# A decoder's local attention in blocks of 32 queries and 64 keys, with norms by ScalarE's root

## The diff under test

Scores are made for blocks of 32 queries and 64 keys, all 16 heads in one piece, into one PSUM slot of 16 times 64 columns: 64 products of 64 x 32 weights and 64 columns in place of 32 of 64 x 64 and 96. The mask is written by eight products of 512 columns in place of eight of 384. The weights of the softmax are transposed in pairs of heads, 16 transposes in place of 32; the two heads of a pair lie in the two halves of the partitions, and so the output is made by 64 products of 64 x 64 and 32 columns in place of 32 of 96 x 64 and 64, spread over both halves of rows and of columns. The values are put in place for this by eight transfers in place of three, with the columns of the value and output weights laid out anew on the host. The maximum, the subtraction, the exponential and the copy of the transposes are one instruction each over 1024 columns. The square sum is clamped by a maximum over pairs with a constant, then a reciprocal on VectorE and a root on ScalarE take the place of the power on GpSimd; GpSimd applies all norms. PSUM slots are given by the expected time of release, and the table of times is another, with the last piece at 27678 in place of 23753.

```diff
+
+
+class Slots:
+
+
+    def __init__(self, n):
+        self.last, self.until, self.place, self.prev = [None] * n, [-1e9] * n, {}, {}
+
+    def take(self, use, until):
+        i = self.until.index(min(self.until))
+        self.place[use], self.prev[use] = i, self.last[i]
+        self.last[i], self.until[i] = use, until
+
+    def slot(self, use):
+        return self.place[use]
+
+    def before(self, use):
+        return self.prev[use]
...
+    SS, SC = [sb([128, 32]) for _ in range(3)], [sb([128, 32, 2]) for _ in range(3)]
...
-    V = [sb([96, 2, 1024]) for _ in range(2)]
-    PP = [sb([128, 16, 96]) for _ in range(3)]
-    VN = [sb([128, 1024]) for _ in range(2)]
-    PT = sb([96, 16, 128])
+    PP = [sb([128, 16, 64]) for _ in range(3)]
+    VN = [sb([128, 1024]) for _ in range(3)]
+    VW = [sb([128, 3, 512]) for _ in range(2)]
+    PT = [sb([128, 1024]) for _ in range(2)]
     OT = [sb([128, 8, 128]) for _ in range(2)]
     SM = [sb([128, 3, 16]) for _ in range(3)]
     FB = [(stats(C), sb([128, 2]), sb([128, 2, 128]), sb([128, 2, 128]), sb([128, 3, 256])) for _ in range(NF)]
 
...
+    freed = {"sh": S.xs, "q0": S.ro_q, "q1": S.ro_k, "t0": S.qT, "t1": S.kT, "s0": S.sub, "p": S.PT, "v": S.vn, "o": S.oT,
+             "wo": S.xxa, "ft": S.fzT, "fg": S.fge, "fa": S.fgm, "fo": S.xxf}
+    frees = {"sh": "xs", "q0": "ro0", "q1": "ro1", "t0": "qT", "t1": "kT", "s0": "mx", "p": "PT", "v": "vn", "o": "oT",
+             "wo": "xxa", "ft": "fzT", "fg": "fge", "fa": "fgm", "fo": "xxf"}
+    bufs = Slots(4)
     for piece, l, k in order:
-        if piece in ("q0", "q1", "t0", "t1", "s0", "s1", "p0", "p1", "v", "o", "wo"):
-            bufs.take((piece, l * NT + k))
-        if piece in ("sh", "ft", "fg", "fa", "fo"):
-            bufs.take((piece, l * NB + k))
-    freed = {"sh": S.xs, "q0": S.ro_q, "q1": S.ro_k, "t0": S.qT, "t1": S.kT, "s0": S.sub0, "s1": S.sub1, "p0": S.pT0,
-             "p1": S.pT1, "v": S.vn, "o": S.oT, "wo": S.xxa, "ft": S.fzT, "fg": S.fge, "fa": S.fgm, "fo": S.xxf}
+        if piece in frees and piece in TILE:
+            bufs.take((piece, l * NT + k), 1000 * (l * NT + k) + TILE[frees[piece]])
+        if piece in frees and piece in BATCH:
+            bufs.take((piece, l * NB + k), 1000 * (l * NT + 2 * k) + BATCH[frees[piece]])
...
+            if piece == "s0":
+                pe.wait_ge(*S.qT.at(n + 1))
+                pe.wait_ge(*S.kT.at(n + 1))
+                pe.wait_ge(*S.halo.at(n + 1))
+                p = claim("s0", n)
+                for blk in range(4):
+                    for bank in range(2):
+                        half = slice(64 * bank, 64 * bank + 64)
+                        pe.matmul(p[32 * blk:32 * blk + 32, 512 * bank:512 * bank + 512].rearrange("p (c k) -> p c k", c=8),
+                                  identb[half, 64 * bank:64 * bank + 32], bc(maskd[half, 1 if k % 2 or blk else 0, :], 1, 8),
+                                  start=True, stop=False, skip_group_check=True)
             if piece in ("s0", "s1"):
                 g = int(piece[1])
-                if g == 0:
-                    pe.wait_ge(*S.qT.at(n + 1))
-                    pe.wait_ge(*S.kT.at(n + 1))
-                    pe.wait_ge(*S.halo.at(n + 1))
-                qT, kT, p = QT[n % 2], KT[n % NKT], claim(piece, n)
-                for blk in range(2):
-                    for bank in range(2):
-                        half = slice(64 * bank, 64 * bank + 64)
-                        pe.matmul(p[64 * blk:64 * blk + 64, 512 * bank:512 * bank + 384], identb[half, half],
-                                  maskd[half, 1 if k % 2 or blk else 0, :], start=True, stop=False, skip_group_check=True)
-                for j in range(4):
-                    for blk in range(2):
+                qT, kT, p = QT[n % 2], KT[n % NKT], ps("s0", n)
+                for c in range(4 * g, 4 * g + 4):
+                    for blk in range(4):
                         for bank in range(2):
-                            rows = slice(64 * bank, 64 * bank + 64)
-                            i = pe.matmul(p[64 * blk:64 * blk + 64, 512 * bank + 96 * j:512 * bank + 96 * j + 96],
-                                          qT[rows, 4 * g + j, 64 * blk:64 * blk + 64],
-                                          kT[rows, 4 * g + j, 64 * blk:64 * blk + 96],
+                            half = slice(64 * bank, 64 * bank + 64)
+                            i = pe.matmul(p[32 * blk:32 * blk + 32, 512 * bank + 64 * c:512 * bank + 64 * c + 64],
+                                          qT[half, c, 32 * blk:32 * blk + 32], kT[half, c, 32 * blk:32 * blk + 64],
                                           start=False, stop=False, skip_group_check=True)
-                i.then_inc(*s_ps[g].up())
-            if piece in ("p0", "p1"):
-                g = int(piece[1])
+                if g:
+                    i.then_inc(*S.s_ps.up())
+            if piece == "p":
                 pe.wait_ge(*S.pn.at(n + 1))
-                p, P = claim(piece, n), PP[n % 3]
-                for j in range(8):
-                    for blk in range(2):
-                        half = slice(64 * blk, 64 * blk + 64)
-                        i = pe.transpose(p[0:96, 512 * blk + 64 * j:512 * blk + 64 * j + 64], P[half, 8 * g + j, :],
+                p, P = claim("p", n), PP[n % 3].rearrange("p x k -> p (x k)")
+                for c in range(8):
+                    for rows in range(2):
+                        half = slice(64 * rows, 64 * rows + 64)
+                        i = pe.transpose(p[:, 512 * rows + 64 * c:512 * rows + 64 * c + 64], P[half, 128 * c:128 * c + 128],
                                          ident[half, half])
-                i.then_inc(*p_ps[g].up())
+                i.then_inc(*S.p_ps.up())
...
             if piece == "o":
-                pe.wait_ge(*S.pT0.at(n + 1))
-                pe.wait_ge(*S.pT1.at(n + 1))
-                pe.wait_ge(*(S.v1 if n % 2 else S.v0).at(48 * (n // 2 + 1)))
-                p, v = claim("o", n), V[n % 2]
-                for h in range(16):
-                    for blk in range(2):
-                        i = pe.matmul(p[64 * (h % 2):64 * (h % 2) + 64, 128 * (h // 2) + 64 * blk:128 * (h // 2) + 64 * blk + 64],
-                                      v[:, blk, 64 * h:64 * h + 64],
-                                      PT[:, 8 * (h // 8) + 4 * (h % 2) + (h % 8) // 2, 64 * blk:64 * blk + 64],
-                                      start=True, stop=True, skip_group_check=True)
+                pe.wait_ge(*S.PT.at(n + 1))
+                pe.wait_ge(*s_v[n % 2].at(128 * (n // 2 + 1)))
+                p, pT, vn, vw = claim("o", n), PT[n % 2], VN[n % 3], VW[n % 2]
+                for e in range(4):
+                    for blk in range(4):
+                        for c in (2 * e, 2 * e + 1):
+                            for u in range(2):
+                                half = slice(64 * u, 64 * u + 64)
+                                if blk == (1, 3)[u]:
+                                    v = vn[half, 512 * u + 64 * c:512 * u + 64 * c + 64]
+                                else:
+                                    v = vw[half, ((0, 0, 1, 2), (0, 1, 2, 2))[u][blk], 64 * c:64 * c + 64]
+                                q0 = 512 * (blk // 2) + 64 * c + 32 * (blk % 2)
+                                i = pe.matmul(p[64 * (c % 2):64 * (c % 2) + 64, 512 * u + 128 * e + 32 * blk:512 * u + 128 * e + 32 * blk + 32],
+                                              v, pT[half, q0:q0 + 32], start=True, stop=True, skip_group_check=True)
                 i.then_inc(*S.o_ps.up())
...
-            if piece in ("ex0", "ex1"):
-                g = int(piece[2])
-                P = PP[n % 3][:, 8 * g:8 * g + 8, :]
-                act.wait_ge(*sub[g].at(n + 1))
-                if g == 0:
-                    act.wait_ge(*S.rs.at(n + 1))
-                    for x in range(8):
-                        h = 2 * (x % 4) + x // 4
-                        i = act.activation(P[:, x, :], P[:, x, :], ACT.Exp, scale=SS[n % 3][:, h:h + 1])
-                    i.then_inc(*S.ex0.up())
-                else:
-                    act.activation(P, P, ACT.Exp).then_inc(*S.ex1.up())
-            if piece in ("pT0", "pT1"):
-                g = int(piece[2])
-                if n and g == 0:
-                    act.wait_ge(*S.o_ps.at(n))
-                act.wait_ge(*p_ps[g].at(n + 1))
-                act.activation(PT[:, 8 * g:8 * g + 8, :].rearrange("p h (b q) -> p b h q", b=2),
-                               ps(f"p{g}", n)[0:96, :].rearrange("p (b h q) -> p b h q", b=2, h=8), ACT.Copy).then_inc(*pT[g].up())
+            if piece == "rt":
+                act.wait_ge(*S.ssum.at(n + 1))
+                act.activation(SS[n % 3], SS[n % 3], ACT.Sqrt).then_inc(*S.rt.up())
+            if piece == "ex":
+                P = PP[n % 3]
+                act.wait_ge(*S.sub.at(n + 1))
```

(161 more changed lines are left out.)

1 line of the change is left out of this document (removed), and 7 rows, old and new, of the table TILE.

## The program it belongs to

```python
def l2norm(t):
    return t / jnp.maximum(jnp.linalg.norm(t, axis=-1, keepdims=True), 1e-12)

def local_attention(q, k, v):
    b, h, n, d = q.shape
    w = WINDOW                                   # 32
    nw = n // w
    ...
    bk2, bv2 = (look(bk), look(bv))              # the block before and the block itself: 64 keys
    ...
    mask = (it < jb) | (it > jb + w) | (jb == -1)
    sim = jnp.einsum('bhwie,bhwje->bhwij', bq, bk2) * QK_SCALE
    sim = jnp.where(mask, -jnp.finfo(sim.dtype).max, sim)
    attn = jax.nn.softmax(sim, -1)
    out = jnp.einsum('bhwij,bhwje->bhwie', attn, bv2)
    return out.reshape(b, h, n, d)

def attn_layer(x, Wqkv, qs, ksc, Wo):
    q, k, v = jnp.split(x @ Wqkv, 3, -1)
    ...
    q = l2norm(q) * qs
    k = l2norm(k) * ksc
    q = q * cos * scale + rotate_half(q) * sin * scale
    k = k * cos * inv + rotate_half(k) * sin * inv
    out = local_attention(q, k, v)
    return out.transpose(0, 2, 1, 3).reshape(b, n, INNER) @ Wo

for i in range(DEPTH):                           # 6
    x = attn_layer(shift_tokens(x), ...) + x
    x = ffn_layer(shift_tokens(x), ...) + x
```

## Baseline

| | |
|---|---|
| time, median of 3 (lowest to highest) | 4593.17 us (4592.66 to 4599.94) |
| span of the profiled execution | 4596.8 us |
| mean granted TensorE clock | 0.956 |
| PE busy | 4085.1 us (89%), 57664 matmuls |
| PEld (weight loads, beside PE) | 3035.9 us (66%) |
| VectorE (DVE) busy | 3862.2 us (84%) |
| ScalarE (ACT) busy | 3501.9 us (76%) |
| GpSimd (POOL) busy | 3640.7 us (79%) |
| chain that ended last | PE 61%, DVE 13%, POOL 12%, issue 8%, ACT 5% |

### One profiled run, no edit

How to read it: one execution, slowest core, us unless ns; L and a number is a source line. 1 busy time by engine, 2 the same in 40 slices (tenths; PEclk the granted TensorE clock), 3 DMA queues, 4 the chain that set the end, 5 groups by cost and what they waited for, 6 DMA issues and landing times.

```text
span 4596.8 us, 140828 instructions
## 1 busy us (share of the span) xinstructions
PE 4085.1 (89%) x57664; PEld 3035.9 (66%) x57664; DVE 3862.2 (84%) x6471; ACT 3501.9 (76%) x6378; POOL 3640.7 (79%) x2624
## 2 busy tenths in 40 slices
PE   7987466557885999999999999999999999999997
PEld 5665345445663667776777767776777777777776
DVE  4664999864555989998999989998999989999994
ACT  4664788874543778887888888887888878888885
POOL 1111888863337999998999999998999999999994
PEclk9999788888997999999999999999999999999999
DMA  2000000000000222222222222222222222222222
GB/s 64 2 2 1 1 1 1 1 1 28 2 2 8 53 55 54 64 66 57 56 60 73 54 61 54 64 69 55 57 59 73 54 61 54 64 70 59 55 58 62
DMA packets 120845, 198.83 MB, mean 43 GB/s; under 512 B 66896, under 2 KB 78224, under 8 KB 120080
## 3 DMA queue, kind: packets, MB, share of 16 engines
q1 hardware_dynamic: 120208, 189.82, 16.7%
HBM read 24.12 MB, written 2.10 MB: 6 GB/s over the span
## 4 chain that ended last, share of the span: by engine, by line
PE 61%; DVE 13%; POOL 12%; issue 8%; ACT 5%; DMA 0%; DVEq 0%; POOLq 0%; SPq 0%; ACTq 0%
PE ps L1306 7%; PE ps L1250 7%; PE ps L1251 6%; PE ps L1317 6%; PE ps L1278 4%; PE ps L1297 3%; PE ps L1290 3%; PE ps L1358 3%; PE ps L1298 3%; POOL arena L1585 3%; POOL arena L1590 2%; PE ps L1347 2%; PE ps L1341 2%; PE ps L1259 2%; DVE arena L1512 2%
## 5 line engine op out<-in xcount | busy, mean ns | idle before, releaser
L1585 POOL TENSOR_TENSOR arena<-arena 128x32 f32<-128x32 f32 x192 | 1138.8, 5931 | 72.3 <-DVE arena L1498 72.3
L1590 POOL TENSOR_TENSOR arena<-arena 128x1024 f32<-128x1024 f32 x384 | 907.1, 2362 | 11.0 <-DVE arena L1489 10.9
L208 POOL TENSOR_SCALAR arena<-arena 128x2 f32<-128x2 f32 x256 | 72.5, 283 | 645.6 <-DVE arena L202 634.4
L1376 ACT ACTIVATE arena<-ps 128x1024 f32<-128x1024 f32 x384 | 391.1, 1021 | 198.3 <-PE ps L1251 193.3
L1488 DVE TENSOR_TENSOR arena<-ps,arena 128x1024 f32<-128x1024 f32 x384 | 468.5, 1220 | 79.6 <-ACT arena L1376 73.3
L1608 POOL TENSOR_TENSOR arena<-arena 128x1536 f32<-128x1536 f32 x192 | 529.0, 2755 | 1.8 <-DVE arena L1522 1.8
L1489 DVE TENSOR_TENSOR arena<-ps,arena 128x1024 f32<-128x1024 f32 x384 | 466.5, 1215 | 0.0
L1306 PEld LDWEIGHTS ps<-arena 96*64 96x64 f32 x12288 | 385.4, 138 | 115.5 <-issue 115.3
L1496 DVE TENSOR_REDUCE arena<-arena 128x32 f32<-128x2048 f32 x192 | 437.0, 2276 | 0.0
L1250 PE MATMUL ps<-arena 128*128 128x512 f32 x768 | 414.5, 622 | 18.4 <-DVE arena L1514 15.8
L1397 ACT ACTIVATE arena<-arena 128x96 f32<-128x96 f32 x1536 | 427.1, 368 | 2.4 <-DVE arena L1514 2.4
(11 more groups left out here) (252 smaller groups left out, 9793.2 us busy)
## 6 DMA issues: line engine op xcount, KB each, us to landing
arena<-arena SPq DMA_DIRECT2D x192, 384.0 KB, 4.3
arena<-arena SPq DMA_DIRECT2D x192, 256.0 KB, 3.7
arena<-arena SPq DMA_DIRECT2D x192, 128.0 KB, 2.3
arena<-in_dWqkv SPq DMA_DIRECT2D x18, 512.0 KB, 3.6
arena<-arena SPq DMA_DIRECT2D x96, 64.0 KB
arena<-arena SPq DMA_DIRECT2D x96, 63.5 KB
arena<-in_dWo SPq DMA_DIRECT2D x6, 512.0 KB, 5.8
arena<-in_x SPq DMA_DIRECT2D x4, 512.0 KB, 7.4
```

The costliest lines, as they stand in the source:

```text
L1585: pool.tensor_tensor(ss[:, 0:32], ss[:, 32:64], mhalf32, ALU.pow).then_inc(*S.rs.up())
L1590: pool.tensor_tensor(a1[:, half], a1[:, half], T2[:, half], ALU.add).then_inc(*radd[g].up())
```

## On the chip

New time over old: 0.9968, so close to no change.

The changed kernel takes 4577.34 us (median of 20 runs, 4570.09 to 4595.98) against 4595.03 us (20 runs) for the kernel before: a ratio of 0.9968, 95% interval 0.996 to 0.9976. It is faster, by 0.3%, where 5% was forecast. The profiled execution spans 4591.7 us, 14 us above the median and only 5 us under the one before, so what is read from the two traces adds up to 5 us and not to the 18 us between the medians.

The account below looks back on a forecast made before the run. TensorE, busy 390 of 400 us, was taken as the bound; transposes -0.5, mask -0.3 and score and output products -0.6 us gave -1.4 us a tile, -270 us in all, about 25 us given back: 4350 us, range 4220 to 4640.

Parts of the forecast that it names:

- TensorE decides: Local attention: TensorE, busy 390 of 400 us, sets the pace, with GpSimd at 378 and VectorE at 371 close behind.
- relief of the others: Local attention: lighter GpSimd, VectorE and ScalarE loads are worth no more by themselves than their gap to TensorE.
- the estimates of 12 us a tile: Local attention: GpSimd and VectorE both fall to an estimated 12 us a tile, ScalarE to 12.5 us.
- GpSimd's added products: GpSimd in local attention: gains about 3.4 us of products a tile while losing its power of 5.93 us.
- The halved transposes: TensorE's transposes of the weights: 32 take 1.03 us and their number halves, -0.5 us a tile.
- the mask with the scores: TensorE: two mask groups of 0.29 us become one, score products become 128 narrower records; together -0.2 us a tile.
- the term of the output products: TensorE: 64 output products in 2.06 us become 128 of half the columns at 11 ns a record, -0.65 us a tile.
- a price for an issue: Score and output products: issue cost decides, taken as 11 ns a record, so 256 records in 2.8 us against 3.4.
- a longer run-out: End of the kernel: a longer run-out gives back about 25 us of the gain.
- The rival told with the forecast: Score and output products: 20.6 ns already is a pair's issue cost, +1.1 us a tile, about 4825 us; chance of slower 0.22.

## Review

### Why the prediction was wrong

The forecast was 4350 us (4220 to 4640), 245 us less; measured were 4577.34 us, 18 us less. The time lies inside the range and on the forecast side, but the gain is a fourteenth of the forecast one. In the steady part there is none: forecast were 1.4 us less of TensorE's work for each tile of 128 tokens; between 2000 and 4400 us its work fell by 0.2 us a tile only, from 15.83 to 15.63, and its idle time rose by 0.4 us, from 0.28 to 0.70, for want of instructions. So a tile takes 0.2 us more than before and misses its forecast by 1.6 us. That the time came out on the right side is owed to the fill of the pipeline, which the forecast did not count.

Right: TensorE decides, and relief of the others is worth little. Before, it was busy 390 of 400 us; after, VectorE, ScalarE and GpSimd stand at 306, 316 and 277 of 400 and it still sets the pace. Their loads came out near the estimates of 12 us a tile (12.5 for ScalarE): 12.5, 12.9 and 11.3. GpSimd's added products were put at 3.4 us a tile and came to 1.9, on which nothing hung. The halved transposes (-0.44 us a tile for -0.5) and the mask with the scores (-0.17 for -0.2) were right too: 128 score products with 64 x 32 weights pass at 12.0 ns a record, where 11 was taken.

**First miss, the term of the output products.** The forecast took 11 ns a record for the scores, an assumption between the 7 ns that full overlap on eight tiles of the array would give and the 20.6 ns of before, and gave it to the output products too, whose weights of 64 x 64 lie on four tiles: 2.06 us to 1.4 us a tile. Measured was 2.10 us, 16.3 ns a record. They stream half the columns that the scores do (32 for 64), so streaming isn't what they wait for; their weights have 64 columns for the scores' 32. With weights of 32 columns in place of 64, the same number of products and the same streamed columns, the step fell to 10.2 ns. So the width of the weights sets it; that it does so through their load is the likely way, which no run here sets apart. The Trainium skill, "TensorE: Matmul & The Clock Gate", section "LDWEIGHTS (loading the stationary operand)", says that a load's time goes by columns, not by rows. The loads of scores and output products agree: 138 ns for 96 rows and 134 ns for 64 rows of 64 columns, 105 ns for 64 rows of 32. Those of the transposes do not fit, with 139 ns for 64 rows of 128 columns, and there the measurement decides. The same page, section "Wait — 56ns, not 53.3ns?", puts the least step from matmul to matmul near 25 ns; these products, spread over four and eight tiles of the array, pass at 10.2 to 16.3 ns, and the measurement decides. This term is 0.7 us of the 1.6 us that a tile misses, or 130 us.

**Second miss, left out of the sum: full-size products behind small ones.** A projection behind its like takes 0.86 + 0.86 us, one behind small products 1.06 + 0.86, and the projection back went from 1.78 us behind the value projection to 1.98 us behind the transposes. By single steps it is 104 ns at the first full product (533 for 429 ns) and 93 ns at the last one ahead of small ones (522 for 429). The new order has one more such change, there and back, around the projections, 0.2 us, and one at the projection back, 0.1 us (213 for 109 ns at its first product): 0.3 us a tile, 58 us. The projections lost 0.1 us a tile more to a lower clock: 25 us of them between 2000 and 4400 us were granted 0.50. The Trainium skill, "TensorEngine Tiling (Array Packing)", section "Key Properties", says that changing the tiling mode drains the engine; the longer steps fit that. With the projections put side by side again the kernel took 4900.64 us, because transposes then waited for VectorE, so its time doesn't tell; but in its trace the projection behind its like begins with a step of 429 ns and the one behind small products with 533 ns. So the neighbour sets it, and not the new kernel's traffic.

**Third miss, the main one for what could have been had: TensorE runs out of instructions.** The forecast had a price for an issue and nothing for the supply behind it. TensorE idled 0.28 us a tile before, for other engines, and 0.70 us after, for none; in the profiled execution 103 us between 2000 and 4400 us. The evidence is this:

- Of the waits, 97 stand inside unbroken runs of 128 loads and 128 matmuls, with no semaphore there. The kernel before had 1 wait for issue in that stretch, the new one 106.
- A packet of 16 KB comes on the instruction queue for every 256 instructions of TensorE, thus 64 bytes for each (means of 255.7 to 256.1 in the seven kernels, its sequencer's instructions counted in). Each of the 106 waits ends 1.2 to 1.6 us after such a packet landed. The packets never start less than 3.2 us apart, in any of the seven kernels (3.3 us in the changed one between 2000 and 4400 us), while 256 instructions of the scores pass in 1.4 us and those of the output products in 2.0 us.
- It isn't traffic: a packet takes 1.06 us in the middle, 1.07 before. Around a wait that ends at 2916.42 us, it is alone on the queues (the DMA view of 2913 to 2917 us of the changed kernel):

```profile
DMA packets 1, 0.02 MB, mean 4 GB/s; under 512 B 0, under 2 KB 0, under 8 KB 0
...
q8 instruction: 1, 0.02, 1.8%
```

- With the same instructions in another order, the scores and the output products each cut in two with a projection between, the waits fell to under 2 us and the time to 4488.64 us, 89 us less. So it is how densely the instructions stand, and not how many there are, that makes the waits.
- With narrow weights alone, 0.8 us a tile less to do, the time stayed at 4578.21 us. With both edits it was 4355.46 us. So what made the dense runs faster was eaten by waits for the next instructions.
- With half of the output products left out, the time fell by 193 us, and waits of 0.45 us a tile were left, now nearly all in the scores.

What delays the fetch itself (when the next 256 are asked for) was not tried. Long waits also cost clock: of that stretch 82 us were granted 0.50, 1.2 GHz, with the narrow weights alone, and none with the halves apart. Between the two kernels compared it makes no difference: 34 us in the changed one, and 31 us in the one before, there behind four waits of about 7 us for GpSimd.

The three together, 0.7, 0.4 (the clock with it) and 0.4 us, account for all but 0.1 us of the 1.6 us by which a tile missed its forecast. The steady part is 0.2 us a tile slower than before, 24 us over the 128 tiles of the middle layers. The pipeline's fill made up for nearly all of it: from the decoder's first projection to the first projection back it is 73.3 us for 95.5, and in its chain of waits VectorE and GpSimd fell from 55 to 20 us. Whether their lighter load or the new table of times did that, no run here sets apart. Another 5 us were there before the decoder begins, and 3 us come at the end. That adds up to the 5 us between the profiled executions; where the rest of the 18 us between the medians comes from stays open. The forecast had nothing for the fill and 25 us for a longer run-out, which did not come: from the last projection back to the end it is 34.9 us for 37.5.

The rival told with the forecast, that 20.6 ns is the cost of issuing a pair, so 4825 us, was wrong as a price: pairs pass at 10 to 16 ns. It was right in kind: the supply of instructions became the limit, in bursts.

### What to carry to other kernels

Price small products by the columns of their weights, and count each change between small and full products (0.2 us in a pair here). Beside the array's time, count the instructions of each dense run against how often 256 new ones arrive (3.3 us apart at the least here); a long run of small products wants to be cut in parts with large ones between, which cost almost nothing here and gave 89 us. A profile that says "issue" inside an unbroken run on TensorE, with more instructions than before, is the sign of it, and until it is gone an experiment that makes those products faster can show no gain, as with the narrow weights here.

### What the runs showed that had not been expected

Instructions can be the limit of an engine at a mean load that is well within their supply: 5.8 us pass between packets in the middle, 3.3 us at least, and still 4% of the time was lost. With the projections side by side, a wait of 1.2 us inside a run was followed by 3.4 us at 1.2 GHz. And 64 x 32 weights with 64 columns of fp32 pass at 12.0 ns a record over eight tiles of the array, 64 x 64 with 96 columns at 24.6 ns over four. So the scores of a tile, 128 records for 64, took as long as before, though they are a third less multiplying; what the finer blocks saved lies in the mask and the transposes.
